# Products of values with the chances as the standing operand: outputs normalised on leaving PSUM and transposed by DMA

### Which function is being tuned?

```python
def attention(latents, context, Wq, Wk, Wv, Wo):       # latents (4, 512, 1024), context (4, 64, 1024), all float32
    hidden = jnp.concatenate([context, latents], axis=1)
    q, k, v = latents @ Wq.T, hidden @ Wk.T, hidden @ Wv.T        # 16 heads, 4 heads, 4 heads of 96
    scores = jnp.einsum('bkgqd,bksd->bkgqs', q, k) / sqrt(96)
    attn = jax.nn.softmax(scores, axis=-1)
    out = jnp.einsum('bkgqs,bksd->bkgqd', attn, v)
    return out @ Wo.T                                   # out as (4, 512, 1536)

x = x + attention(layernorm(x), ctx_4096, Wq, Wk, Wv, Wo)
x = x + ffn(layernorm(x), w_gate, w_up, w_down)         # weights and activations rounded to 8 bits
```

### What does the change do?

The products with the values exchange their operands. Before, 96 columns of values stand in TensorE and 512 queries of transposed chances move, 14 matmuls a head, and the output comes with its 96 elements on the partitions. Now 128 queries of chances stand and 96 columns of values move, 14 matmuls for each of 4 query tiles, 56 a head, and the output has queries on the partitions. There the inverse of the sum is a scalar of the partition, so ScalarE and VectorE multiply by it as they take the output from PSUM in 4 pieces of 128 by 96, and GpSimd's scaling of the chances goes. The factor of 512 that it applied is added as a logarithm to the exponential's bias, by a VectorE instruction behind each maximum; the inverse of the sums is taken once a head instead of once a tile. The outputs of a group of 4 heads are collected (o_nat) and brought to the layout of the output projection by 2 DMA transposes, in place of 3 copies (o3 to o2). The buffers of the exponentials go from 4 to 3, a tile of values' products waits for its own tile of chances only, and events on the engines and some side work near the end move in the order.

```diff
-HIGH, LOW = 5.0, 5.9
-NF = 4
+HIGH, LOW = 2.5, 3.4
+NF = 3
+NI = 3
...
-    values = [("PV", *divmod(s - 2, H), t) for t in range(ST)] if 2 <= s < B * H + 2 else []
+    values = [("PV", *divmod(s - 2, H), t) for t in range(TT)] if 2 <= s < B * H + 2 else []
...
-        return (3 if o[3] < TT else 2) * 0.217
+        return (3 * TT + 2) * 0.0425
...
-LAND, LATE, KEPT, TURN = 6.0, 5.0, 8.0, 6.4
+LAND, LATE, KEPT, TURN = 6.0, 5.0, 8.0, 4.2
...
             dve.append((t + -0.62, "max", b, j, k))
-            dve.append((t + 2.0, "invert", b, j, k))
+            if k == TT - 1:
+                dve.append((t + 3.0, "invert", b, j))
             act += [(t + 1.4, "exp", b, j, k), (t + HIGH, "high", b, j, k)]
-            pool += [(t + 2.4, "scaled", b, j, k), (t + LOW, "low", b, j, k)]
-            free = END["PV", *divmod(b * H + j - 2, H), TT] + 0.3 if b * H + j >= 2 else 0.0
+            pool.append((t + LOW, "low", b, j, k))
+            free = END["PV", *divmod(b * H + j - 2, H), k] + 0.3 if b * H + j >= 2 else 0.0
             sp.append((max(t + TURN, free), "turn_p", b, j, k))
-        elif o[0] == "PV" and o[3] == TT:
+        elif o[0] == "PV" and o[3] == TT - 1:
             b, j = o[1:3]
             act.append((t + -0.7, "out_hi", b, j))
             dve.append((t + 0.58, "out_lo", b, j))
-            if HEADS[j % G] == G - 1:
-                sp.append((t + 0.78, "move_o", b, j // G))
+            if j % G == G - 1:
+                sp += [(t + 1.8 + 0.1 * i, "turn_o", b, j // G, i) for i in range(2)]
...
+        ("o_nat", [P, TT, 2, G * HD], F16),
         ("x_acc", [P, TT, D], F32),
         ("wo2", [P, 2, 2, HALF], F16),
-        ("o2", [P, 2, 2, QC, T], F16),
-        ("o3", [P, 2, T], F16),
+        ("o2", [P, 2, TT, 2 * QC, P], F16),
...
-    def out_rows(j):
-
-        kv, g = group_of(j)
-        if g == G - 1:
-            return o3[0:HD, 0, :], o3[0:HD, 1, :]
-        return o2[0:HD, kv % 2, 0, g, :], o2[0:HD, kv % 2, 1, g, :]
+    def out_part(j, t, half):
+
+        g = group_of(j)[1]
+        return o_nat[:, t, half, g * HD:(g + 1) * HD]
+
+    def out_sum(t):
+        return ps_o[:, t * HD:(t + 1) * HD]
+
+    def inverse(b, j, t):
+        return inv_sum[:, head(b, j) % NI, t:t + 1]
...
-            if t == 0 and head(b, j) >= 2:
-                sp.wait_ge(pv_done, head(b, j) - 1)
+            if head(b, j) >= 2:
+                sp.wait_ge(pv_done, tile(b, j, t) - 2 * TT + 1)
             sp.wait_ge(p_low, tile(b, j, t) + 1)
             sp.nop(nofuse=True)
             sp.dma_start_transpose(pT[:, j % 2, :, t * P:(t + 1) * P], p_nat[:, t % NN, :]).then_inc(p_turned[t], EV)
...
-        def move_o(b, kv):
-
-            sp.wait_ge(o_lo_s, head(b, kv * G + HEADS.index(G - 1)) + 1)
-            for c in range(QC):
-                sp.dma_start(o2[HD:P, kv % 2, :, c, :], o3[32 * c:32 * c + 32, :, :]).then_inc(o_moved, EV)
+        def turn_o(b, kv, i):
+
+            sp.wait_ge(o_lo_s, head(b, (kv + 1) * G))
+            n = b * KV + kv - 2
+            if n >= 0 and i == 0:
+                filled(sp, (n // KV, ("WO", n % KV, TT - 1, 1)))
+            sp.nop(nofuse=True)
+            rows = slice(2 * i, 2 * i + 2)
+            sp.dma_start_transpose(o2[:, kv % 2, rows, :, :].rearrange("p t c q -> p (t c) q"),
+                                   o_nat[:, rows, :, :].rearrange("p t h d -> p (t h d)")).then_inc(o_turned[i], EV)
...
-        def chances_scaled(b, j, t):
-
-            f = p_f[:, tile(b, j, t) % NF, :]
-            pool.wait_ge(inv_done, tile(b, j, t) + 1)
-            nc.gpsimd.tensor_scalar(f, f, inv_sum[:, j % 2, t:t + 1], P_UP, ALU.mult, ALU.mult).then_inc(p_scaled, 1)
...
-                pe.wait_ge(o_lo_s, head(b, (kv + 1) * G))
-                pe.wait_ge(o_moved, (b * KV + kv + 1) * QC * EV)
+                pe.wait_ge(o_turned[0], (b * KV + kv + 1) * EV)
+            if t == 2 and h == 0:
+                pe.wait_ge(o_turned[1], (b * KV + kv + 1) * EV)
             if t == 0:
                 if b:
                     pe.wait_ge(wo_in[h], ((b - 1) * KV + kv + 1) * EV)
                 else:
                     freed(pe, ITEM["o", kv, h])
             claim(use)
-            ts = slice(t * P, (t + 1) * P)
+            o = o2[:, kv % 2, t, :, :]
             ws = [slice(c * 512, (c + 1) * 512) for c in range(QC)]
-            three(bank(use)[:], [(o2[:, kv % 2, 0, c, ts], o2[:, kv % 2, 1, c, ts], wo2[:, h, 0, w], wo2[:, h, 1, w])
+            three(bank(use)[:], [(o[:, c, :], o[:, QC + c, :], wo2[:, h, 0, w], wo2[:, h, 1, w])
                                  for c, w in enumerate(ws)], True, True)
...
         def pv_tile(b, j, t):
+
             kv = j // G
             if t == 0:
                 if j == 0:
                     evacuated(pe, values_use(b))
                 if head(b, j):
                     pe.wait_ge(o_lo_s, head(b, j))
-                for i in range(TT):
-                    pe.wait_ge(p_turned[i], (head(b, j) + 1) * EV)
-            o = ps_o[0:HD, :]
-            p = pT[:, j % 2, :, :]
-            row = t if t < TT else TT + b % 2
-            nc.tensor.matmul(o, v_lo[:, row, kv, :], p[:, t, :], start=(t == 0), stop=False)
-            mm = nc.tensor.matmul(o, v_hi[:, row, kv, :], p[:, t, :], start=False, stop=(t == TT))
-            if t < TT:
-                nc.tensor.matmul(o, v_hi[:, t, kv, :], p[:, ST + t, :], start=False, stop=False)
-            else:
-                mm.then_inc(pv_done, 1)
+            pe.wait_ge(p_turned[t], (head(b, j) + 1) * EV)
+            p = pT[:, j % 2, :, t * P:(t + 1) * P]
+            for m in range(ST):
+                row = m if m < TT else TT + b % 2
+                nc.tensor.matmul(out_sum(t), p[:, m, :], v_lo[:, row, kv, :], start=(m == 0), stop=False)
+                nc.tensor.matmul(out_sum(t), p[:, m, :], v_hi[:, row, kv, :], start=False, stop=False)
+            for m in range(TT):
+                mm = nc.tensor.matmul(out_sum(t), p[:, ST + m, :], v_hi[:, m, kv, :], start=False, stop=(m == TT - 1))
+            mm.then_inc(pv_done, 1)
...
-                                 accum_out=sums[:, j % 2, t:t + 1]).then_inc(p_done, 1)
+                                 accum_out=sums[:, head(b, j) % NI, t:t + 1]).then_inc(p_done, 1)
 
         def chances_hi(b, j, t):
 
-            act.wait_ge(p_scaled, tile(b, j, t) + 1)
+            act.wait_ge(p_done, tile(b, j, t) + 1)
             if head(b, j):
                 act.wait_ge(p_turned[t], head(b, j) * EV)
             elif t < TT:
@@ -1163,13 +1173,15 @@
             nc.scalar.activation(p_nat[:, t % NN, 0:S], p_f[:, tile(b, j, t) % NF, :], ACT.Copy).then_inc(p_high, 1)
 
         def out_hi(b, j):
-            kv, g = group_of(j)
-            act.wait_ge(pv_done, head(b, j) + 1)
-            if j % G == 0 and head(b, j) >= 2 * G:
-                filled(act, (b if kv >= 2 else b - 1, ("WO", (kv - 2) % KV, TT - 1, 1)))
-            if g == G - 1 and head(b, j) >= G:
-                act.wait_ge(o_moved, (head(b, j) // G) * QC * EV)
-            nc.scalar.activation(out_rows(j)[0], ps_o[0:HD, :], ACT.Copy, scale=1.0 / P_UP).then_inc(o_hi_s, 1)
+
+            act.wait_ge(inv_done, head(b, j) + 1)
+            act.wait_ge(pv_done, (head(b, j) + 1) * TT)
+            if j % G == 0 and head(b, j):
+                for i in range(2):
+                    act.wait_ge(o_turned[i], head(b, j) // G * EV)
+            for t in range(TT):
+                ins = nc.scalar.activation(out_part(j, t, 0), out_sum(t), ACT.Copy, scale=inverse(b, j, t))
+            ins.then_inc(o_hi_s, 1)
...
-            dve.wait_ge(s_done, tile(b, j, t) + 1)
-            nc.vector.tensor_reduce(neg_max[:, j % 2, t:t + 1], scores(t), AX.X, ALU.max,
-                                    negate=True).then_inc(mx_done, 1)
-
-        def invert(b, j, t):
-            dve.wait_ge(p_done, tile(b, j, t) + 1)
-            nc.vector.reciprocal(inv_sum[:, j % 2, t:t + 1], sums[:, j % 2, t:t + 1]).then_inc(inv_done, 1)
+            n, top = tile(b, j, t), neg_max[:, j % 2, t:t + 1]
+            dve.wait_ge(s_done, n + 1)
+            nc.vector.tensor_reduce(top, scores(t), AX.X, ALU.max, negate=True).then_inc(mx_raw, 1)
+            dve.wait_ge(mx_raw, n + 1)
+            nc.vector.tensor_scalar(top, top, LOG_P_UP, None, ALU.add).then_inc(mx_done, 1)
+
+        def invert(b, j):
+            n = head(b, j) % NI
+            dve.wait_ge(p_done, tile(b, j, TT - 1) + 1)
+            nc.vector.reciprocal(inv_sum[:, n, :], sums[:, n, :]).then_inc(inv_done, 1)
 
         def out_lo(b, j):
-            hi, lo = out_rows(j)
             dve.wait_ge(o_hi_s, head(b, j) + 1)
-            nc.vector.scalar_tensor_tensor(lo, ps_o[0:HD, :], 1.0 / P_UP, hi, ALU.mult, ALU.subtract).then_inc(
-                o_lo_s, 1)
+            for t in range(TT):
+                ins = nc.vector.scalar_tensor_tensor(out_part(j, t, 1), out_sum(t), inverse(b, j, t), out_part(j, t, 0),
```

(34 more changed lines are left out.)

### What does the profiler show before the change?

How to read it: one execution, slowest core, us unless ns; L and a number is a source line. 1 busy time by engine, 2 the same in 40 slices (tenths; PEclk the granted TensorE clock), 3 DMA queues, 4 the chain that set the end, 5 groups by cost and what they waited for, 6 DMA issues and landing times.

```text
span 1556.7 us, 23732 instructions
## 1 busy us (share of the span) xinstructions
PE 1495.4 (96%) x8007; PEld 749.9 (48%) x8007; DVE 1097.8 (71%) x2017; ACT 637.8 (41%) x1166; POOL 649.9 (42%) x843
## 2 busy tenths in 40 slices
PE   5999989999899999999999999979899999999999
PEld 3544445554444655444465544434444444444444
DVE  6345764666586456768566767763898999999995
ACT  4356555555456554555555555650111111111110
POOL 3178785555479545558655555671000000000000
PEclk9999999999999999999999999999999999999999
DMA  9299998878999875999979999998943333234223
GB/s 270 59 256 220 275 250 194 196 179 230 292 276 233 209 177 136 242 305 250 248 150 221 252 273 283 229 202 231 315 121 90 87 86 99 77 86 111 79 71 95
DMA packets 487663, 297.87 MB, mean 191 GB/s; under 512 B 405853, under 2 KB 444305, under 8 KB 486417
## 3 DMA queue, kind: packets, MB, share of 16 engines
q1 hardware_dynamic: 487569, 296.68, 77.2%
HBM read 143.13 MB, written 46.69 MB: 122 GB/s over the span
## 4 chain that ended last, share of the span: by engine, by line
PE 75%; SPq 8%; DMA 7%; POOL 4%; DVE 4%; issue 2%; ACT 1%; DVEq 0%; ACTq 0%
PE ps_s L1622 18%; PE ps_g L949 10%; PE ps_g L950 10%; PE ps_g L951 10%; PE ps_g L1669 9%; PE ps_s L1046 7%; SPq L820 4%; DMA pT<-p_nat 3%; PE ps_o L1062 3%; PE ps_o L1063 3%; PE ps_o L1065 3%; POOL p_nat L927 1%; POOL p_f L922 1%; SPq L800 1%; PE ps_s L1047 1%
## 5 line engine op out<-in xcount | busy, mean ns | idle before, releaser
L927 POOL TENSOR_TENSOR p_nat<-p_f,p_nat 128x512 f16<-128x512 f32 x256 | 302.1, 1180 | 101.3 <-ACT p_nat L1163 101.2
L922 POOL TENSOR_SCALAR p_f<-p_f,small 128x576 f32<-128x576 f32 x256 | 208.8, 816 | 296.8 <-DVE small L1285 296.0
L1280 DVE TENSOR_REDUCE small<-ps_s 128x1 f32<-128x576 f32 x256 | 192.1, 751 | 192.5 <-PE ps_s L1047 191.8
L1152 ACT ACTIVATE p_f<-ps_s,small 128x576 f32<-128x576 f32 x256 | 188.0, 734 | 168.1 <-DVE small L1280 163.5
L1046 PE MATMUL ps_s<-k,q 96*128 96x512 f16 x768 | 223.9, 381 | 8.7 <-ACT p_f L1152 5.3
L1622 PE MATMUL ps_s<-w_gu_sb,xT 128*128 128x512 bf16 (+1 forms) x1152 | 226.5, 357 | 5.6 <-DVE g_sb L1761 4.1
L1163 ACT ACTIVATE p_nat<-p_f 128x576 f16<-128x576 f32 x256 | 173.3, 677 | 141.8 <-POOL p_f L922 82.3
L1694 ACT ACTIVATE g_sb<-g_sb,sx 128x512 f32<-128x512 f32 (+1 forms) x128 | 74.5, 582 | 376.6 <-DVE g_sb L1761 329.1
L1607 POOL TENSOR_TENSOR rstd<-var_eps,minus_half 128x1 f32<-128x1 f32 x16 | 8.8, 548 | 425.6 <-DVE var_eps L1716 425.6
L1622 PEld LDWEIGHTS ps_s<-w_gu_sb,xT 128*128 128x128 bf16 x1152 | 112.3, 98 | 117.3 <-DVE g_sb L1761 8.6
L949 PE MATMUL ps_g<-wo,o 128*128 128x512 f16 x384 | 146.1, 380 | 4.1 <-DVE x_acc L1348 2.6
(11 more groups left out here) (124 smaller groups left out, 2487.2 us busy)
## 6 DMA issues: line engine op xcount, KB each, us to landing
w_in<-w_gu SPq DMA_DIRECT2D x40, 512.0 KB, 4.8
wq<-wq_c SPq DMA_DIRECT2D x36, 512.0 KB, 5.1
wo<-wo_c SPq DMA_DIRECT2D x24, 768.0 KB, 5.6
gu_q<-w_t SPq DMA_DIRECT2D x44, 256.0 KB, 4.6
w_in<-w_dn SPq DMA_DIRECT2D x8, 1376.0 KB, 7.1
x_ln<-x SPq DMA_DIRECT2D x17, 512.0 KB, 3.6
x_acc<-x SPq DMA_DIRECT2D x4, 2048.0 KB, 8.7
x<-x_acc SPq DMA_DIRECT2D x8, 1024.0 KB, 8.5
```

What stands on the lines that cost most here:

```text
L922: nc.gpsimd.tensor_scalar(f, f, inv_sum[:, j % 2, t:t + 1], P_UP, ALU.mult, ALU.mult).then_inc(p_scaled, 1)
L927: nc.gpsimd.tensor_tensor(h[:, S + C:2 * S], f[:, 0:T], h[:, 0:T], ALU.subtract)
L1152: nc.scalar.activation(p_f[:, tile(b, j, t) % NF, :], scores(t), ACT.Exp, bias=neg_max[:, j % 2, t:t + 1], accum_out=sums[:, j % 2, t:t + ...
L1280: nc.vector.tensor_reduce(neg_max[:, j % 2, t:t + 1], scores(t), AX.X, ALU.max, negate=True).then_inc(mx_done, 1)
```

### How fast was the old version?

| what | value |
|---|---|
| time, median of 3 runs | 1553.87 us (1553.52 to 1557.43) |
| span of the profiled execution | 1556.7 us |
| TensorE (PE) busy | 1495.4 us, 96% |
| VectorE (DVE) busy | 1097.8 us, 71% |
| GpSimd (POOL) busy | 649.9 us, 42% |
| ScalarE (ACT) busy | 637.8 us, 41% |
| transfers | 487,663 packets, 297.87 MB, 77.2% of the 16 DMA engines |

### What did the forecast say?

The prediction took TensorE to set the pace in the attention (busy 345.7 of 350 us), transfers close behind at 0.97. Saving 41 us less 17 us of new waits left 24 us: 1530 us, range 1503 to 1580 us.

### Did it help?

New time over old: 1.0098, so slower.

| kernel | median | against the kernel before, same chip |
|---|---|---|
| before | 1555.55 us | |
| after | 1571.22 us (1567.8 to 1574.08) | 1.0098 [1.0078, 1.0118] |

Medians are of four runs; ratios stand with their 95% interval in brackets. The change makes the kernel slower by 1.0%, about 15 us. The profiled executions have spans of 1556.7 and 1568.5 us. The difference arises in the attention: its last output product starts at 1095.4 us before and at 1107.6 us after, and what follows takes 461 us in both.

A forecast was written before the change was run, and what follows sets the result against it.

The forecast's parts named there:

- GpSimd's scaling: In the attention's chain from scores to chances: its removal seldom matters to TensorE, as that chain seldom holds it; no gain counted.
- The gain on TensorE: Values' products: 96-column matmuls follow after about 0.04 us, 2.4 us a head instead of 3.02, saving 41 us over 64 heads.
- The strongest way to the other side: Values' products: long runs keep only 0.065 us each, 3.64 us a head, 40 us more, about 1594 us; slower had 0.33.
- The price of the transfers: Attention's DMA transfers, at a share of 0.97: a sixth more transposed columns in shorter steps cost 17 us of new waits.
- transfers that fill up altogether: Attention's DMA engines becoming full: an outcome between 1530 and about 1594 us, with no size or chance of its own.
- Where the wait would fall: The 17 us of new waits were taken as TensorE's waits for chances, which came to 16.8 us before at the values' products.
- the extra instructions on VectorE and ScalarE: In the attention, they lie beside TensorE's path; no time was counted for them.

### Why was the prediction wrong?

**The gain on TensorE: right.** The step was that 96-column matmuls, each with another standing operand, would follow each other after about 0.04 us, 2.4 us a head in place of 3.02, 41 us in all. The trace shows 14 in 0.59 us, 0.042 us each. The strongest way to the other side, that long runs of them keep a pace of only 0.065 us, is refuted. The Trainium skill, TensorE: Matmul & The Clock Gate, Back-to-back issue gap, gives for an isolated matmul a gap of N/2.4 + 2.5 ns for N columns; for 96 columns that is an estimate of 42.5 ns, and the trace agrees. It also gives, for a stream of loads and matmuls, about 81 ns each at 128 columns and about 131 ns at 512. Here 56 loads and matmuls in a row kept 42 ns at 96 columns, about half of the first figure at three quarters of its columns, and matmuls of 512 columns started 216 ns apart, not 131; for this kernel the measurement decides.

**The price of the transfers: the step that failed.** The prediction saw that the DMA engines were at 0.97 in the middle of the attention, and that 49,152 more transposed columns came on while the steps were to be shorter. It put that at 17 us of new waits, without a row that gave this size. Measured, what stands against the gain is about 50 us, in two parts. It had also named transfers that fill up altogether as an outcome between its 1530 us and its worst case of 1594 us, without a price; that is what came, at 1571 us, with the DMA engines at 1.00 in the same stretch.

| between the two profiled executions | us |
|---|---|
| values' products, 896 matmuls at 0.216 us to 3,584 at 0.0425 us | -41 |
| TensorE's waits in the attention, 33.4 to 67.8 us | +34 |
| mean granted clock 0.992 to 0.982 (estimate) | +16 |
| sum; the spans differ by | +9; +11.8 |

The second part was not in the prediction at all. After a wait of 5.03 us TensorE came back at half its clock (a 512-column and a 64-column matmul took 0.47 us together where they had taken 0.25), and more such waits took the mean clock down.

**The main cause of the measured outcome:** the attention was paced by the transfers almost as much as by TensorE. The 41 us that the shorter matmuls save came back, for the larger part as waits behind late transfers and as a lower clock after them, and the outputs' transposes, at 14 us, made the change a loss. Of TensorE's 67.8 us of waits, 18.0 are for a DMA transpose itself (of outputs 10.9, of the layernorm's result 7.1), and 24.7 more stand straight behind a wait of ScalarE's for one. Five runs bear on it. 42 transposes that nobody needs, 48,384 columns, put into the unchanged kernel with one buffer of exponentials fewer, cost 37 us. The changed kernel with its outputs' transposes cut to a twelfth took 1.0008 of the time of the unchanged one: 14 us less than with them whole, but nothing of the matmul gain showed. With 60 reloads of weights cut short in both kernels the unchanged one gained 16 us and the changed one 38 us, and the changed one was then the faster by 8 us. With both cuts it took 1520.4 us, 21 us below the unchanged kernel with the reloads cut (1541.1 us), or 19 us by their ratios to the unchanged kernel. So transfers are shown for about half of the 41 us; the other half is open (below).

**Where the wait would fall: wrong.** It was expected at the values' products, as waits for turned chances. In the changed kernel there are none there. A late transpose keeps ScalarE from overwriting a tile of chances (92.5 us of waits, from 59.0), the next exponential stands behind that in ScalarE's order, and TensorE waits for the bank of scores (34.8 us, from 5.3). Eight such waits of TensorE's, 24.7 of the 34.8 us, follow this way. The transfer that is late is the one that was expected; the engine that shows it is two steps away.

**GpSimd's scaling, the buffer and the order: not at fault.** The prediction let GpSimd's scaling count for nothing; its busy time fell from 650 to 446 us, and the kernel was no faster. One exponential buffer fewer in the unchanged kernel cost nothing (1.0005 [0.9992, 1.0019]). The prediction also put the extra instructions on VectorE and ScalarE at nothing; no run tests them alone. The new order isn't at fault: with the old places of the high half, the low half and the transpose the changed kernel took 1.0146 of before, more than with the new ones (1.0098).

**What stays open.** Of the 41 us, about 20 are still missing with both cuts made, the outputs' transposes and the reloads of weights. The sums close there too (41 saved, 14 us more waits than the unchanged kernel with the reloads cut, 6 us by the clock, 21 left; the spans differ by 21.8). TensorE still waits 19.6 us for exponentials in that run. In its trace five of these waits, 11.6 us, come straight behind a wait of ScalarE's for a transposed tile, so late transfers are still the larger part; in three of the five ScalarE had 1 to 3 us of other work in between. How much of the rest belongs to ScalarE's and VectorE's order in shorter steps was not separated. Nor was the load of the 16 DMA engines told from the single queue on SyncE: no run has the outputs' transposes on ScalarE's queue. By the Trainium skill, DMA: Bandwidth & Descriptors, Silent corruption: two transposing streams in flight at once, transposes issued from two engines can silently corrupt each other when they are in flight together; no run here shows that.

### What carries over to other kernels?

When the engine that is 96% busy is made faster, look first at who is second: with the DMA engines at 0.97 in the same stretch, the saving of 41 us on TensorE did not come out, and 34 us of new waits came in. Price such a collision by a row or a probe, not by a guess. Spare transposes in the unchanged kernel, 42 issues with 48,384 columns, cost 37 us and would have warned that 17 us was too little. They would not have given the price itself: in the changed kernel cutting 45,056 columns of the outputs' transposes, with their issues left in place, gave back only 14 us, and most of the 50 us that stood against the gain was still there. Count the clock with the waits: it cost about 16 us (an estimate from its mean) on top of the 34.

### What did the runs show of the hardware?

The issue of one transpose of chances (128 by 1152) holds SyncE's queue for at least 1.24 us (medians of 1.38 us in the kernel before and 1.52 us in the kernel after). The longest took 9.2 us, with the DMA engines at 1.01 while it lasted. Everything behind it in the queue is issued later by that, small transfers too.

A standing operand of 128 by 128 was changed every 0.042 us for 56 matmuls on end, though the record of one load is 0.098 us long: these loads followed one another faster than their length in the trace says.
